# Twelve more pairs of maxima banks in the expert stage, rounds of six maxima in the first 26 attention rounds, and another order at the start

**Profiler page.** The page is one execution under the profiler, slowest core; times in us unless marked ns, Lnnn a source line. Parts: engine busy times, 40 slices in busy tenths (PEclk is TensorE's granted clock), DMA queues, the critical chain, the costliest instruction groups (busy, mean ns, idle before and its releaser), DMA issues.

```text
span 857.1 us, 15727 instructions; the slowest of 8 cores (847.1 to 857.1 us)
## 1 busy us (share of the span) xinstructions
PE 821.5 (96%) x6100; PEld 439.2 (51%) x6100; DVE 724.2 (84%) x1152; ACT 670.7 (78%) x1311; POOL 175.1 (20%) x146
## 2 busy tenths in 40 slices
PE   4899999999989999999999999999999999999998
PEld 3798999979984333333333333333333333332334
DVE  3866899999976999999999999999999999990902
ACT  3874545555536889989989898898899889889995
POOL 2841678888861000000000000000000000000000
PEclk9999999999997999999999999999999999999999
DMA  7586993110000020320402122040231001001001
GB/s 227 160 232 236 160 186 81 37 39 2 1 2 2 1 38 26 44 38 2 68 2 38 40 29 38 2 69 1 38 56 14 1 2 14 1 1 14 1 1 50
DMA packets 27650, 42.73 MB, mean 50 GB/s; under 512 B 6772, under 2 KB 19188, under 8 KB 26000
## 3 DMA queue, kind: packets, MB, share of 16 engines
q1 hardware_dynamic: 26200, 41.58, 22.7%
q10 hardware_dynamic: 1376, 0.14, 0.1%
HBM read 27.54 MB, written 11.57 MB: 46 GB/s over the span
## 4 chain that ended last, share of the span: by engine, by line
PE 35%; DVE 33%; issue 1%; ACT 0%; DVEq 0%
DVE mx L1265 32%; PE banks L1171 18%; PE banks L1154 10%; PE banks L1146 7%; PE banks L1197 1%; ACT pr L1253 0%; DVE aT L1320 0%; DVE nm L130 0%; DVE base L1324 0%; ACT aT L1258 0%; PE banks L1221 0%; DVE quotient L1313 0%; DVE turned L146 0%; ACT oT L1240 0%; PE banks L1215 0%
## 5 line engine op out<-in xcount | busy, mean ns | idle before, releaser
L1253 ACT ACTIVATE pr<-banks 128x512 f32<-128x512 f32 x1024 | 525.7, 691 | 57.0 <-PE banks L1154 56.3
L1265 DVE TENSOR_REDUCE mx<-banks 128x1 f32<-128x512 f32 x768 | 478.4, 683 | 30.4 <-PE banks L1146 29.9
L1154 PE MATMUL banks<-qr,kr 64*128 64x512 f32 x1024 | 330.5, 438 | 0.5 <-PEq L242 0.5
L1146 PE MATMUL banks<-kr,qr 62*128 62x512 f32 x768 | 268.2, 440 | 9.3 <-DVE mx L1265 1.4
L1171 PE MATMUL banks<-pr,v 128*32 128x512 f32 x2048 | 274.6, 608 | 1.5 <-ACT oT L1240 1.5
L1154 PEld LDWEIGHTS banks<-qr,kr 64*128 64x128 f32 x1024 | 162.5, 185 | 148.2 <-ACT pr L1253 125.5
L1146 PEld LDWEIGHTS banks<-kr,qr 62*128 62x128 f32 x768 | 124.9, 185 | 147.2 <-ACT pr L1253 88.9
L969 DVE TENSOR_REDUCE mx<-banks 128x2 f32<-128x1024 f32 x128 | 148.4, 1219 | 4.2 <-PE banks L503 2.7
L473 PE MATMUL banks<-xT,experts 64*128 64x512 f32 x768 | 138.6, 393 | 0.7 <-issue 0.7
L473 PEld LDWEIGHTS banks<-xT,experts 64*128 64x128 f32 x768 | 101.6, 186 | 5.8 <-issue 0.9
L485 PE MATMUL banks<-experts,part 64*128 64x256 f32 x768 | 87.2, 287 | 2.8 <-issue 2.8
(11 more groups left out here) (116 smaller groups left out, 380.1 us busy)
## 6 DMA issues: line engine op xcount, KB each, us to landing
kr<-k_parts_d SPq DMA_DIRECT2D x96, 128.0 KB, 5.2
k_parts_d<-part SPq DMA_DIRECT2D x16, 512.0 KB, 4.8
x_place<-in_x SPq DMA_DIRECT2D x8, 512.0 KB, 7.4
qr<-q_parts_d SPq DMA_DIRECT2D x48, 64.0 KB, 2.3
raw<-in_L_ffn_Wg SPq DMA_DIRECT2D x8, 256.0 KB, 6.4
raw<-in_L_ffn_Wu SPq DMA_DIRECT2D x8, 256.0 KB, 6.4
raw<-in_L_ffn_Wd SPq DMA_DIRECT2D x8, 256.0 KB, 6.5
q_parts_d<-part SPq DMA_DIRECT2D x4, 512.0 KB, 4.2
```

Source lines behind the costliest of these rows:

```text
L1146: nc.tensor.matmul(bank_of("m", n), c.qr[to % SLOTS][r0:r0 + TOP, t * P:(t + 1) * P], c.kr[to % SLOTS][r0:r0 + TOP, b * GT:(b + 1) * GT], ...
L1154: nc.tensor.matmul(bank_of("s", x), c.kr[s % SLOTS][r0:r0 + GROUP, k0:k0 + P], c.qr[s % SLOTS][r0:r0 + GROUP, j * GT:(j + 1) * GT], start= ...
L1253: nc.scalar.activation(pr[:, x % PROBS, :], bank_of("s", x), ACT.Exp).then_inc(st_read, 1)
L1265: nc.vector.reduce_max(c.mx[to % 2][:, grp, t, b:b + 1], bank_of("m", n), AX.X).then_inc(sc_read, 1)
```

**Starting point.**

| | before |
|---|---|
| time, median of 3 runs | 858.22 us (855.82 to 907.17) |
| profiled execution: its own time | 859.04 us |
| profiled execution: span of the slowest core | 857.1 us |
| spans of the eight cores | 847.1 to 857.1 us |
| granted TensorE clock, mean of a core | 0.990 to 1.000 |

**Reference program.**

```python
xn = layernorm(x)                                   # x: 2 x 4096 x 256
# attention, 16 heads of 16
q, k, v = xn @ Wq.T + bq, xn @ Wk.T + bk, xn @ Wv.T + bv
probs = softmax(einsum('bqhd,bkhd->bhqk', q * HD ** -0.5, k))
attn = einsum('bhqk,bkhd->bqhd', probs, v) @ Wo.T + bo
# experts: every token through all eight, weights from the router
w = routing_weights(xn, Wr, temperature)            # b x t x 8
h = silu(xn @ Wg[e]) * (xn @ Wu[e])
ffn = sum over e of w[..., e] * (h @ Wd[e])
out = x + attn + ffn
```

**Modification.**

`MORE_PAIRS = 12` puts 12 pairs (24 banks) of the third super into the expert stage, so that 140 pairs are spread over the same 168 places. The attention phase is left with 744 banks: the first 26 rounds take six each in a new order of work, the later ones seven in the old order. Which row group a score matmul of a round uses now follows from the number of maxima before it. The wait for the constant rows of the third slot moves to where that slot is first read. At the start TensorE runs three matmuls on a tile of ones whose result is unused, and ScalarE normalizes the first tokens before it copies the first transposed weight.

```diff
@@ -185,6 +185,7 @@
 STEPS = E * OWN
 EARLY_SUPERS = 2
 PAIRS = OT * BANKS
+MORE_PAIRS = 12
 PLACES = 6
 FIRST_STEP = 2
 ROUTE_LINKS = 23
@@ -297,6 +298,7 @@
         small_high = sem("router_high_and_bias_ready")
         stats_done, std_done, norm_given, xn_done = sem("stats_done"), sem("std_done"), sem("norm_given"), sem("xn_done")
         xn_upper = sem("xn_upper_tiles_done")
+        ones_first = sem("first_values_set")
         unit_full, unit_high = sem("unit_full"), sem("unit_high_ready")
         free_act, free_dve = sem("unit_freed_by_scalar"), sem("unit_freed_by_vector")
         parts_stored = [sem(f"parts_stored{i}") for i in range(PRING)]
@@ -333,7 +335,7 @@
 
         def pair_at(step, place):
 
-            n, total, pairs = (step - FIRST_STEP) * 2 * PLACES + place, (STEPS - FIRST_STEP) * 2 * PLACES, EARLY_SUPERS * PAIRS
+            n, total, pairs = (step - FIRST_STEP) * 2 * PLACES + place, (STEPS - FIRST_STEP) * 2 * PLACES, EARLY_SUPERS * PAIRS + MORE_PAIRS
             if 0 <= n < total and (n + 1) * pairs // total > n * pairs // total:
                 return n * pairs // total
             return None
@@ -437,6 +439,9 @@
                                                 start=(m == 0), stop=(m == len(terms) - 1))
                 return last
 
+            pe.wait_ge(c.v_ones, 2)
+            for n in range(3):
+                nc.tensor.matmul(bank(UBANKS - 1), c.v[:, n * P:(n + 1) * P], c.v[:, 0:GT], start=True, stop=True)
             pe.wait_ge(ident_ready, 1)
             for n, (kind, g, i) in enumerate(UNITS):
                 out = bank(n % UBANKS)
@@ -493,6 +498,9 @@
                 t, b = divmod(idx, BANKS)
                 if idx == 0:
                     wait_first_rows(pe, c, s)
+                    if s == SLOTS - 1:
+
+                        pe.wait_ge(c.ones_in, CONSTANT_ROWS * DMA)
                 if idx == BANKS // 2:
                     wait_rest_of_keys(pe, c, s)
                 if n >= 2:
@@ -682,7 +690,6 @@
 
                 if unit == ("w", 0, 0):
                     root(0)
-                if unit == ("x", 0, 0):
                     norm(0)
                 if unit == ("v", 0, 0):
                     root(1)
@@ -764,6 +771,8 @@
             nc.gpsimd.memset(ident[:, :], 0.0).then_inc(zeroed, 1)
             nc.gpsimd.memset(before[:, :, :], 1.0).then_inc(zeroed, 1)
             nc.gpsimd.memset(ones[:, :], 1.0).then_inc(ones_set, 1)
+            nc.gpsimd.memset(c.v[:, 0:2 * GT], 1.0).then_inc(ones_first, 1)
+            pool.wait_ge(ones_first, 1)
             nc.gpsimd.memset(c.v_heads[:, :, :, HD:VH], 1.0).then_inc(c.v_ones, 1)
             nc.gpsimd.memset(c.v[:, KB * VW:KB * VW + VC - VH], 1.0).then_inc(c.v_ones, 1)
 
@@ -966,7 +975,7 @@
                     s, idx = divmod(n, PAIRS)
                     t, b = divmod(idx, BANKS)
                     dve.wait_ge(pair_full, n + 1)
-                    nc.vector.tensor_reduce(c.mx[s][:, :, t, b], pair_banks(n).rearrange("p (g k) -> p g k", g=2), AX.X,
+                    nc.vector.tensor_reduce(c.mx[s % 2][:, :, t, b], pair_banks(n).rearrange("p (g k) -> p g k", g=2), AX.X,
                                             ALU.max).then_inc(pair_read, 1)
                     if n == PAIRS - 1:
                         dve.wait_ge(pair_read, PAIRS)
@@ -997,8 +1006,19 @@
 RING = 7
 LAST_ROWS = P - 2 * HD
 SUPER_BANKS = 2 * OT * BANKS
-LATER_BANKS = (SUPERS - EARLY_SUPERS) * SUPER_BANKS
-ROUND = "smmssmsvsmmssmvms"
+MORE_BANKS = 2 * MORE_PAIRS
+LATER_BANKS = (SUPERS - EARLY_SUPERS) * SUPER_BANKS - MORE_BANKS
+SIX, SEVEN, SLOW_ROUNDS = "mssmmssvssmmssmv", "smmssmsvsmmssmvms", 26
+
+
+def pattern(r):
+    return SIX if r < SLOW_ROUNDS else SEVEN
+
+
+def maxima_before(r):
+
+    slow = min(r, SLOW_ROUNDS)
+    return min(slow * SIX.count("m") + (r - slow) * SEVEN.count("m"), LATER_BANKS)
 
 
 def bank_turns():
@@ -1006,7 +1026,7 @@
     turns, n = [], 0
     for r in range(SUPERS * ROUNDS):
         i = 0
-        for kind in ROUND:
+        for kind in pattern(r):
             if kind == "s":
                 turns.append(("s", r * SPR + i))
                 i += 1
@@ -1018,7 +1038,6 @@
 
 TURNS = bank_turns()
 TURN = {turn: place for place, turn in enumerate(TURNS)}
-PER_ROUND = ROUND.count("m")
 
 
 def attention_phase(nc, a, c):
@@ -1070,21 +1089,21 @@
 
             kb, rest = divmod(i, SPR // 2)
             j, turn = divmod(rest, 2)
-            return kb, (turn + r) % 2, j
+            return kb, (turn + maxima_before(r)) % 2, j
 
         def place(r, kb, grp, j):
 
-            return kb * (SPR // 2) + j * 2 + (grp + r) % 2
+            return kb * (SPR // 2) + j * 2 + (grp + maxima_before(r)) % 2
 
         def maximum_of(n):
 
-            s, own = divmod(n, SUPER_BANKS)
+            s, own = divmod(n + MORE_BANKS, SUPER_BANKS)
             idx, grp = divmod(own, 2)
             return EARLY_SUPERS + s, grp, idx // BANKS, idx % BANKS
 
         def maxima_in(rounds):
 
-            return range(min(rounds * PER_ROUND, LATER_BANKS), min((rounds + 1) * PER_ROUND, LATER_BANKS))
+            return range(maxima_before(rounds), maxima_before(rounds + 1))
 
         @block.sync
         def _(sp):
@@ -1134,12 +1153,9 @@
 
             def max_bank(n):
                 to, grp, t, b = maximum_of(n)
-                if n % SUPER_BANKS == 0:
+                if (n + MORE_BANKS) % SUPER_BANKS == 0:
                     wait_first_rows(pe, c, to)
-                    if to == SLOTS - 1:
-
-                        pe.wait_ge(c.ones_in, CONSTANT_ROWS * DMA)
-                if n % SUPER_BANKS == BANKS:
+                if (n + MORE_BANKS) % SUPER_BANKS == BANKS:
                     wait_rest_of_keys(pe, c, to)
                 wait_bank("m", n)
                 r0 = GROUP * grp
@@ -1149,7 +1165,7 @@
             def score(s, r, i):
                 x = (s * ROUNDS + r) * SPR + i
                 wait_bank("s", x)
-                kb, grp, j = slot_of(r, i)
+                kb, grp, j = slot_of(s * ROUNDS + r, i)
                 r0, k0 = GROUP * grp, (2 * r + kb) * P
                 nc.tensor.matmul(bank_of("s", x), c.kr[s % SLOTS][r0:r0 + GROUP, k0:k0 + P], c.qr[s % SLOTS][r0:r0 + GROUP, j * GT:(j + 1) * GT],
                                  start=True, stop=True).then_inc(st_full, 1)
@@ -1169,7 +1185,7 @@
                     for j in range(2):
                         q = 2 * grp + j
                         last = nc.tensor.matmul(pv[VC * q:VC * (q + 1), c0:c1], values_and_one(2 * s + grp, 2 * r + kb),
-                                                pr[:, (s * ROUNDS + r) % 2 * SPR + place(r, kb, grp, j), c0:c1],
+                                                pr[:, (s * ROUNDS + r) % 2 * SPR + place(s * ROUNDS + r, kb, grp, j), c0:c1],
                                                 start=(first and c0 == 0), stop=last_kb, skip_group_check=True)
                 if c1 == GT:
                     last.then_inc(pv_done, 1)
@@ -1182,7 +1198,7 @@
                 for r in range(ROUNDS):
                     before = (s, r - 1) if r else (s - 1, ROUNDS - 1)
                     scores, maxima, sets = iter(range(SPR)), iter(maxima_in(s * ROUNDS + r)), iter(range(2))
-                    for kind in ROUND:
+                    for kind in pattern(s * ROUNDS + r):
                         if kind == "s":
                             score(s, r, next(scores))
                         elif kind == "m":
@@ -1248,7 +1264,7 @@
                         x = rounds * SPR + i
                         if rounds >= 2 and i in (0, SPR // 2):
 
-                            act.wait_ge(pv_done, 2 * (rounds - 2) + 1 + slot_of(r, i)[0])
+                            act.wait_ge(pv_done, 2 * (rounds - 2) + 1 + slot_of(rounds, i)[0])
                         act.wait_ge(st_full, x + 1)
                         nc.scalar.activation(pr[:, x % PROBS, :], bank_of("s", x), ACT.Exp).then_inc(st_read, 1)
             keep_sums(SUPERS - 1)
@@ -1268,7 +1284,7 @@
 
                 if s < EARLY_SUPERS:
                     return negate_maxima(nc, c, s)
-                dve.wait_ge(sc_read, (s - EARLY_SUPERS + 1) * SUPER_BANKS)
+                dve.wait_ge(sc_read, (s - EARLY_SUPERS + 1) * SUPER_BANKS - MORE_BANKS)
                 return negate_maxima(nc, c, s)
 
             def moved(s):
@@ -1282,8 +1298,8 @@
                 maximum(n)
                 if links:
                     links.pop(0)()
-                if (n + 1) % SUPER_BANKS == 0:
-                    links = list(chain(EARLY_SUPERS + n // SUPER_BANKS))
+                if (n + MORE_BANKS + 1) % SUPER_BANKS == 0:
+                    links = list(chain(EARLY_SUPERS + (n + MORE_BANKS) // SUPER_BANKS))
             for step in links:
                 step()
```

**Forecast.** VectorE was taken to set the pace in both the expert and attention stages. Expert cost +14.1, attention gain -13, end of maxima +0.2, start -0.3 and query wait +0.5 gave about +1.5 us: 859.5 us, range 853 to 866.

**Effect.** New time over old: 1.0026, so close to no change.

| | before | after |
|---|---|---|
| time, median of 20 runs each | 857.36 us | 859.36 us |
| ratio after to before, 95% interval | | 1.0026 (1.0016 to 1.0035) |
| profiled execution: its own time | 859.04 us | 860.17 us |
| profiled execution: span of the slowest core | 857.1 us | 858.2 us |
| first to last reduction of a pair | 151.2 us | 161.1 us |

The account below looks back on a forecast made before the run.

Parts of the forecast that it names:

- VectorE sets the pace of the expert stage, and more pairs lengthen it: Expert stage: VectorE reduces pairs almost without gaps while TensorE has matmuls ready, so nothing hides twelve more pairs, about 14 us.
- Each pair costs the mean interval, 1.17 us, together 14 us: Expert stage: each of twelve added pairs costs 1.17 us, the interval less one 2.7 us wait; +14.1 us in the sum.
- A round loses 0.5 us with its seventh maximum, 13 us over 26 rounds: Attention stage: one maximum fewer shortens a round from 4.61 to 4.1 us, so 26 rounds gain 13 us.
- A wait of 0.5 us for the fourth super's queries: Attention stage: the fourth head pair's maxima begin about 17.3 rounds in, soon after their queries are requested; +0.5 us.
- 0.2 us for the end of the maxima: Attention stage: rounds carrying maxima stay nearly the same in number, 109.7 before and 110 after, costing about 0.2 us.
- The start brings 0.2 us: Kernel start: normalizing at about 11.1 instead of 11.24 us brings 0.2 us, little from unused matmuls; -0.3 us in the sum.
- The way to the other side, rounds of 4.0 us and a faster start: Strongest faster case: attention rounds of 4.0 us, no query wait, start 1 to 2 us faster; about 854 us, no separate chance.

**Why the prediction was right, and which of its terms were wrong.**

The forecast was 859.5 us, a sum of +1.5 us; measured were 859.36 us, +2.0 us. That the total came so close is luck. The cost in the expert stage was put 4.2 us too high (14.1 for 9.9), and the gain in the first 26 attention rounds 4.2 us too high on the slowest core (13 for 8.8) and 5.6 us on the average of the cores. The direction of both, and that they nearly balance, was right.

The main cause of the outcome: moving twelve pairs of maxima into the expert stage costs 9.9 us there, since VectorE is at its limit in that stage, and gives back 7 to 8 us in the attention phase, mainly since a round with one maximum fewer is then held by TensorE. A pair costs 0.83 us where it goes (161.1 less 151.2 us, by twelve). Where it leaves, one maximum fewer in each of the first 26 rounds brings 0.24 us a round, 4.61 less 4.37 us, 6.1 us in all.

- *VectorE sets the pace of the expert stage, and more pairs lengthen it.* Right. With every reduction over half the columns the stage with 140 pairs fell from 161.1 to 149.5 us.
- *Each pair costs the mean interval, 1.17 us, together 14 us.* This term was mis-sized: it measured 9.9 us. The mean mixed two things. VectorE goes from start to start in 1.13 us; at 38 places without a pair it waits unseen for TensorE and takes 1.25 us, and once 3.7 us. A new pair brings 1.13 us and fills an empty place, so that the wait there shrinks; the waits in all went from 7.6 to 3.9 us. With four more pairs in place of twelve the stretch was 154.5 us, 0.82 us for each, so the cost is linear over this range.
- *A round loses 0.5 us with its seventh maximum, 13 us over 26 rounds.* This step failed: 0.24 us, 6.1 us over 26 rounds. The prediction took VectorE to set the pace of a round of seven, took off its 0.61 us and put the other engines' limit at 4.1 us by eye. It was 4.37 us, and TensorE's work nearly gives it: two sets of value matmuls at 1.0 us, and twice between them a first pair of score matmuls at 0.43 us and three more pairs at 0.24 us, 4.3 us in all. With VectorE's reductions over half the columns the round stayed at 4.37 us; with ScalarE's exponentials halved as well it was 4.26 us. A round of seven fell only from 4.61 to 4.54 us with VectorE's work halved, so VectorE was the last limit there by 0.07 us and not by 0.5.
- *The rest of the attention gain* was not forecast. From the first exponential to the 27th round it took 8.8 us less on the slowest core, 6.1 of them from the rounds' length; TensorE was at its lower clock (half of full speed) for 3.4 us after the first rounds' start in place of 6.8, so a set of value matmuls took 1.40 us once, where it had been 1.86 us twice. On the average of the cores the first 26 rounds gained 7.4 us. How long TensorE is at the lower clock differs between the cores of one execution, so I don't count it to the change: cores whose clock did not fall in these rounds took 120.2 us for them before (three cores) and 113.5 us after (two cores), 6.7 us less. What makes the 0.6 us beyond the 6.1 is open.
- *A wait of 0.5 us for the fourth super's queries.* There is none in the trace. The wait came at another place that I had not looked at: the query rows of the last pair of heads, with their maxima, are complete only at 781.9 us, and TensorE waited 1.1 us for them. From the 27th round to the end, where the forecast had 0.2 us for the end of the maxima (round 110 and not 109.7), the kernel took 0.5 us more on the slowest core, this wait included, and 0.2 us more on the average, where one core of before had a stretch at the lower clock.
- *The start brings 0.2 us* (the sum took 0.3). Nothing is shown: with the start alone the ratio to the kernel before was 0.9997 (0.9977 to 1.0016). The unused matmuls end at about 8.3 us, and the first transposes of tokens at 12.05 us took 1.97 us, about as slow as without them (2.02 us). Effects below 2 us stay open.
- *The way to the other side, rounds of 4.0 us and a faster start.* Neither came: even with the work of both readers of the banks halved a round of six took 4.26 us.

**What to carry to other kernels.**

When work moves from one saturated stage to another, price it on both sides by the engine that will bind after the move, not by the one that binds now: list what each engine takes alone for the shortened round and take the longest, before a gain is counted. Where an engine seems saturated, look at the intervals between starts and not at the mean; a few long ones among many short ones are waits, and they can be filled. And moving work earlier or later changes when a producer is finished: check each later point that waits for it, as here the start of the last pair of heads, where TensorE waited 5.65 us when the maxima ended 1.4 rounds later than in the changed kernel.

**What the hardware showed that was not expected.**

- An engine can wait without an idle microsecond in the profile: a reduction of 1,024 PSUM columns is recorded with 1.22 us and starts again after 1.13 us, so waits of up to 0.09 us disappear in the overlap, and of a wait of 0.12 us only 0.03 us would show.
- Between a set of value matmuls and the next score matmuls TensorE takes 0.43 us for the first pair in the chain of waits where later ones take 0.24 us, in the rounds of six shown here: with two changes a round, about 0.4 us. Why the first is longer was not tested.
- The ring of seven PSUM banks carried seven matmuls between two sets of value matmuls with little loss: the round took 4.37 us, and 4.26 us when both readers had half the work. Of eight in a row the last stood 0.49 us behind the seventh. With the matmuls split eight and six the rounds took 4.63 or 4.50 us, depending on their order.
- Three matmuls of 512 columns, done 3.7 us before the next transposes of tokens, did not make these faster. The granted clock was 0.87 and 0.73 of full speed in the first and second 15 us of the changed kernel's slowest core, and 1.00 and 0.93 before; other cores of the same execution differ as much, so this is no effect of the change that I can show.
